# Attention over a graph with residual and layer norm, one core: x also comes transposed from DRAM

**Profile.** One profiled execution on the slowest core, in us unless ns is written; L12 is line 12 of the kernel. 1 busy time (PEld: TensorE's weight loads), 2 busy tenths in 40 slices (PEclk: granted clock), 3 DMA queues, 4 the chain that ended last, 5 costly groups with the idle time before them and its releaser, 6 DMA issues.

```text
span 264.6 us, 5563 instructions
## 1 busy us (share of the span) xinstructions
PE 253.7 (96%) x1542; PEld 206.8 (78%) x1542; DVE 230.5 (87%) x607; ACT 214.0 (81%) x389; POOL 212.0 (80%) x282
## 2 busy tenths in 40 slices
PE   7978999999999999999999999999999999999991
PEld 6957787878878877887878778788878888788790
DVE  0989879996999989899899979899899978898665
ACT  4599979897898969888897978989699879878623
POOL 1356997978499998999888989999979999996553
PEclk9999999999999999999999999999999999999997
DMA  6999744264376852667547752947628558010104
GB/s 196 331 374 354 255 162 145 92 208 147 124 233 206 267 167 65 220 218 221 159 134 230 228 172 108 277 159 222 214 48 249 167 185 266 4 41 2 40 0 123
DMA packets 34438, 46.41 MB, mean 175 GB/s; under 512 B 1648, under 2 KB 26224, under 8 KB 34416
## 3 DMA queue, kind: packets, MB, share of 16 engines
q1 hardware_dynamic: 34272, 46.14, 54.7%
q10 hardware_dynamic: 144, 0.00, 0.0%
HBM read 41.95 MB, written 4.19 MB: 174 GB/s over the span
## 4 chain that ended last, share of the span: by engine, by line
PE 91%; DVE 4%; ACT 2%; DMA 1%; issue 1%; POOL 0%; DVEq 0%; SPq 0%
PE turned L590 20%; PE S L566 18%; PE mix L617 15%; PE S L574 9%; PE mix L625 6%; PE mix L623 6%; PE mix L624 6%; PE aux L656 2%; PE aux L527 2%; PE S L617 1%; DMA x_turn<-in_x_dram 1%; DVE masked L891 1%; DVE leaky L866 1%; PE mix L514 1%; DVE probsT_lo L952 1%
## 5 line engine op out<-in xcount | busy, mean ns | idle before, releaser
L385 POOL TENSOR_SCALAR adj_sb<-adj_sb 128x1024 f32<-128x1024 int32 x64 | 78.5, 1226 | 20.0 <-DMA adj_sb<-in_adj_dram 8.7
L590 PE MATMUL turned<-ident,probs 128*128 128x128 f32 x512 | 76.7, 273 | 3.0 <-DVE probsT_lo L952 1.6
L590 PEld LDWEIGHTS turned<-ident,probs 128*128 128x128 f32 x512 | 61.3, 140 | 20.1 <-issue 7.4
L773 ACT ACTIVATE probs<-masked,negmax 128x1024 f32<-128x1024 f32 x64 | 74.4, 1162 | 1.5 <-DVE negmax L891 0.9
L765 ACT COPY leaky<-S 128x896 f32<-128x896 f32 (+7 forms) x63 | 40.4, 641 | 22.3 <-PE S L574 15.0
L952 DVE TENSOR_TENSOR probsT_lo<-turned,probsT_hi 128x512 fp32r<-128x512 f32 x64 | 43.9, 686 | 12.4 <-ACT probsT_hi L783 11.6
L866 DVE SCALAR_TENSOR_TENSOR leaky<-S,leaky 128x896 f32<-128x896 f32 (+7 forms) x63 | 45.7, 726 | 8.8 <-ACT leaky L765 8.8
L891 DVE CUSTOM_DVE_ANT_0 masked<-leaky,adj_sb,oldmin 128x896 f32<-128x896 f32 (+6 forms) x56 | 49.6, 886 | 1.3
L783 ACT CAST probsT_hi<-turned 128x512 fp32r<-128x512 f32 x64 | 38.6, 603 | 10.3 <-PE turned L590 9.9
L617 PE MATMUL mix<-probsT,x_sb 128*128 128x512 f32 x90 | 43.6, 593 | 0.0
L878 DVE CUSTOM_DVE_ANT_0 masked<-S,adj_sb 128x128 f32<-128x128 f32 (+6 forms) x56 | 38.0, 678 | 0.0
(11 more groups left out here) (93 smaller groups left out, 430.6 us busy)
## 6 DMA issues: line engine op xcount, KB each, us to landing
adj_sb<-in_adj_dram SPq DMA_DIRECT2D x31, 1024.0 KB, 5.3
x_sb<-in_x_dram SPq DMA_DIRECT2D x8, 512.0 KB, 6.3
out_dram<-normed SPq DMA_DIRECT2D x15, 256.0 KB, 5.4
x_turn<-in_x_dram SPq DMA_DIRECT2D x7, 512.0 KB, 3.8
adj_sb<-in_adj_dram SPq DMA_DIRECT2D x2, 512.0 KB, 5.6
x_turn<-in_x_dram SPq DMA_DIRECT2D x2, 256.0 KB, 3.3
out_dram<-normed SPq DMA_DIRECT2D x2, 128.0 KB, 2.1
a_sb<-in_L_gnn_a_dram SPq DMA_DIRECT2D x3, 0.5 KB, 5.9
```

The source lines that it names most:

```text
L385: nc.gpsimd.tensor_scalar(mask[:, t % RA], adj_sb[:, t % RA], -1.0, BIG, ALU.add, ALU.mult) \
L590: mm = nc.tensor.transpose(turned[:, half, k * P:(k + 1) * P], probs[:, t % 2, j * P:(j + 1) * P], ident[:])
L773: nc.scalar.activation(probs[:, t % 2], masked[:, t % 2], ACT.Exp, bias=negmax[:, c:c + 1], scale=-1.0, accum_out=rowsum[:, c:c + 1]).then ...
```

**Timings so far.**

| what | value |
|---|---|
| time, median of 3 runs | 267.25 us (266.69 to 267.58) |
| the profiled execution: its time, and its span | 266.85 us, 264.6 us |
| busy: TensorE, weight load, VectorE, ScalarE, GpSimd | 253.7, 206.8, 230.5, 214.0, 212.0 us |
| chain that ended last: TensorE, VectorE, ScalarE | 91%, 4%, 2% |
| granted TensorE clock, mean | 0.993 |

**Task.**

```python
def _edge_scores(h, a_k):
    e = jnp.einsum('bid,bjd->bij', h * a_k[:, 0], h)
    return jax.nn.leaky_relu(e, negative_slope=0.2)
scores = jnp.where(adj == 1, _edge_scores(h, a_0), NEG_INF)   # and 2, 3, 4 with a_1, a_2, a_3
alpha = jax.nn.softmax(scores, axis=-1)
x = _layernorm(x + jnp.einsum('bij,bjd->bid', alpha, h), axis=-1)   # h is x
```

**Change tried.**

`kernel()` hands the program a second copy of x, transposed by numpy to features by nodes. It is loaded in place of the x that TensorE turned (two buffers in place of one, a row of 1024 values per partition). TensorE's transposes of x go, in the prologue and in each batch; ScalarE and VectorE read `xT_sb` in SBUF where they read PSUM; ScalarE's pass for `u_sb` and GpSimd's subtraction go, and VectorE makes `u_lo` in one operation, a_0 * x - u_hi. The four parts are made in other steps of the batch than before (the constants at the top). The diff, without the renaming of semaphores:

```diff
+    U_HIGH, U_HIGH_FIRST = (0, 3), (2, 4)
+    U_LOW, U_LOW_FIRST = (1, 6), (4, 6)
+    H_SPLIT, H_SPLIT_FIRST = (2, 4), (3, 5)
...
-        u_sb = sb("u_sb", [P, HALF])
-        x_turn = sb("x_turn", [P, TB, D])
+        xT_sb = sb("xT_sb", [P, 2, N])
...
+        def halves_at(s, steady, first):
+
+            n, at = s // TB + 1, s % TB
+            steps_of = first if n == 1 else steady
+            return [(n, steps_of.index(at))] if at in steps_of and 1 <= n < B else []
...
             for half in range(2):
-                sp.dma_start(x_turn[:, half * G:(half + 1) * G], x_b[0][:, half * G:(half + 1) * G]) \
-                    .then_inc(x_first_loaded[half], 16)
+                cols = slice(half * HALF, (half + 1) * HALF)
+                sp.dma_start(xT_sb[:, 0, cols], xT[0][:, cols]).then_inc(xT_first_loaded[half], 16)
             sp.dma_start(adj_sb[:, 0, :], adj_p[0][:, 0]).then_inc(adj_first_loaded, 16)
             sp.dma_start(adj_sb[:, 1, :], adj_p[0][:, 1]).then_inc(adj_loaded[0], 16)
-            sp.wait_ge(xT_ready, 2)
-            sp.dma_start(x_turn[:], x_b[1]).then_inc(x_turn_loaded, 16)
             for q in range(1, RA // 2):
                 sp.dma_start(adj_sb[:, 2 * q:2 * q + 2, :], adj_p[q]).then_inc(adj_loaded[q], 16)
+                if q == 1:
+                    sp.dma_start(xT_sb[:, 1], xT[1]).then_inc(xT_loaded, 16)
                 if q < 3:
                     sp.dma_start(x_sb[:, q - 1], x_b[q - 1]).then_inc(x_loaded[q - 1], 16)
             for k, a in ((1, a_1), (2, a_2), (3, a_3)):
...
                 n = s // TB + 2
                 if s % TB == G and n < B:
 
-                    sp.wait_ge(xT_ready, due(r, 2 * BATCHES, 2 * n))
+                    sp.wait_ge(h_lo_ready, due(r, 2 * BATCHES, 2 * (n - 1)))
                     own_turn(sp, r, sp_turn)
-                    sp.dma_start(x_turn[:], x_b[index(r, BATCHES, n)]).then_inc(x_turn_loaded, 16)
+                    sp.wait_ge(u_lo_ready, due(r, 2 * BATCHES, 2 * (n - 2) + 1))
+                    if s == G:
+                        sp.wait_ge(first_u_lo_ready, 2)
+                    own_turn(sp, r, sp_turn)
+                    sp.dma_start(xT_sb[:, n % 2], xT[index(r, BATCHES, n)]).then_inc(xT_loaded, 16)
...
-            def split_low_u(r, n, half):
-
-                cols = slice(half * HALF, (half + 1) * HALF)
-                pool.wait_ge(u_ready, due(r, 2 * BATCHES, 2 * n + half - 1))
-                own_turn(pool, r, pool_turn)
-                nc.gpsimd.tensor_tensor(u_lo[:, n % 2, cols], u_sb[:], u_hi[:, n % 2, cols].bitcast(F32),
-                                        ALU.subtract).then_inc(u_lo_ready, 1)
...
-                for n, half in x_turned_in(s - 1 if s == G + 2 else s - 2):
-                    if s != G + 3:
-                        split_low_u(r, n, half)
...
-            def turn_x(r, s, n, half):
-
-                to = turned[:, half] if n == 0 else aux
-                if n == 0:
-                    pe.wait_ge(x_first_loaded[half], 16)
-                elif half == 0:
-                    pe.wait_ge(x_turn_loaded, due(r, 16 * BATCHES, 16 * n))
-                if s >= BACK + 2:
-
-                    pe.wait_ge(y_ready, due(r, PERIOD, s - (BACK + 2) + G))
-                for k in range(G):
-                    mm = nc.tensor.transpose(to[:, k * P:(k + 1) * P], x_turn[:, half * G + k, :], ident[:])
-                mm.then_inc(xT_ready, 1)
...
             def first_scores():
 
                 for half, done in ((0, first_S_ready), (1, S_ready)):
                     cols = slice(half * HALF, (half + 1) * HALF)
                     if half == 0:
+                        pe.wait_ge(u_hi_ready, 1)
+                        pe.wait_ge(first_h_left_ready, 1)
+                    else:
                         pe.wait_ge(h_hi_ready, 1)
-                    else:
-                        pe.wait_ge(first_h_right_ready, 1)
...
+                    pe.wait_ge(first_u_lo_ready, 2)
+                elif t == G:
                     pe.wait_ge(u_lo_ready, 1)
-                elif t == G:
-                    pe.wait_ge(u_lo_ready, 2)
                 elif J == 0:
                     pe.wait_ge(h_lo_ready, due(r, 2 * BATCHES, 2 * (t // TB) + 2))
-                    pe.wait_ge(u_lo_ready, due(r, 2 * BATCHES, 2 * (t // TB) + 2))
+                    pe.wait_ge(u_lo_ready, due(r, 2 * BATCHES, 2 * (t // TB) + 1))
...
-                if t == 0:
-
-                    pe.wait_ge(u_lo_ready, 2)
...
-                for n, half in x_turned_in(BACK + G * g - 2):
-
-                    pe.wait_ge(u_ready, due(r, 2 * BATCHES, 2 * n + half - 1))
...
-            keep_busy(9)
-            turn_x(0, 0, 0, 0)
-            turn_x(0, 0, 0, 1)
-            keep_busy(6)
+            keep_busy(15)
...
-                for n, half in x_turned_in(s):
-                    turn_x(r, s, n, half)
...
             def high_h(r, n, half):
 
-                act.wait_ge(xT_ready, due(r, 2 * BATCHES, 2 * n + half + 1))
-                nc.scalar.copy(h_hi[:, n % 2, half * HALF:(half + 1) * HALF], turned[:, half] if n == 0 else aux[:]) \
-                    .then_inc(h_hi_ready, 1)
+                nc.scalar.copy(h_hi[:, n % 2, half * HALF:(half + 1) * HALF],
+                               xT_sb[:, n % 2, half * HALF:(half + 1) * HALF]).then_inc(h_hi_ready, 1)
 
             def high_u(r, n, half):
-                nc.scalar.mul(u_hi[:, n % 2, half * HALF:(half + 1) * HALF], turned[:, half] if n == 0 else aux[:],
-                              a_sb[:, 0:1]).then_inc(u_hi_ready, 1)
-
-            def whole_u(r, n, half):
-
-                act.wait_ge(u_lo_ready, due(r, 2 * BATCHES, 2 * n + half))
-                nc.scalar.mul(u_sb[:], aux[:], a_sb[:, 0:1]).then_inc(u_ready, 1)
+
+                if n >= 1 and half == 0:
+                    act.wait_ge(xT_loaded, due(r, 16 * BATCHES, 16 * n))
+                nc.scalar.mul(u_hi[:, n % 2, half * HALF:(half + 1) * HALF],
+                              xT_sb[:, n % 2, half * HALF:(half + 1) * HALF], a_sb[:, 0:1]).then_inc(u_hi_ready, 1)
...
             act.wait_ge(a_loaded, 16)
-            act.wait_ge(xT_ready, 1)
+            act.wait_ge(xT_first_loaded[0], 16)
             high_u(0, 0, 0)
-            high_h(0, 0, 0)
-            act.wait_ge(first_h_right_ready, 1)
+            act.wait_ge(xT_first_loaded[1], 16)
+            high_h(0, 0, 1)
             high_u(0, 0, 1)
...
-                for n, half in x_turned_in(s - 1):
-
-                    act.wait_ge(h_lo_ready, due(r, 2 * BATCHES, 2 * n + half + 1))
-                    high_u(r, n, half)
-                    whole_u(r, n, half)
                 if 0 <= s - TURN < T:
                     copy_turned(r, s - TURN, 0)
-                for n, half in x_turned_in(s):
+                for n, half in halves_at(s, U_HIGH, U_HIGH_FIRST):
+                    high_u(r, n, half)
+                for n, half in halves_at(s, H_SPLIT, H_SPLIT_FIRST):
                     high_h(r, n, half)
...
             def low_h(r, n, half):
                 cols = slice(half * HALF, (half + 1) * HALF)
-                nc.vector.tensor_tensor(h_lo[:, n % 2, cols], turned[:, half] if n == 0 else aux[:],
+                nc.vector.tensor_tensor(h_lo[:, n % 2, cols], xT_sb[:, n % 2, cols],
                                         h_hi[:, n % 2, cols].bitcast(F32), ALU.subtract).then_inc(h_lo_ready, 1)
 
-            def first_low_u(c0, c1, done):
-                nc.vector.scalar_tensor_tensor(out=u_lo[:, 0, c0:c1], scalar=a_sb[:, 0:1],
-                                               in0=turned[:, c0 // HALF, c0 % HALF:c0 % HALF + c1 - c0],
-                                               in1=u_hi[:, 0, c0:c1].bitcast(F32),
+            def low_u(n, c0, c1, done):
+                nc.vector.scalar_tensor_tensor(out=u_lo[:, n % 2, c0:c1], scalar=a_sb[:, 0:1],
+                                               in0=xT_sb[:, n % 2, c0:c1], in1=u_hi[:, n % 2, c0:c1].bitcast(F32),
                                                op0=ALU.mult, op1=ALU.subtract).then_inc(done, 1)
...
-            dve.wait_ge(xT_ready, 2)
-            nc.vector.tensor_copy(h_hi[:, 0, HALF:N], turned[:, 1]).then_inc(first_h_right_ready, 1)
+            dve.wait_ge(xT_first_loaded[0], 16)
+            nc.vector.tensor_copy(h_hi[:, 0, 0:HALF], xT_sb[:, 0, 0:HALF]).then_inc(first_h_left_ready, 1)
             dve.wait_ge(a_loaded, 16)
 
+            dve.wait_ge(u_hi_ready, 1)
+            low_u(0, 0, P, first_u_lo_ready)
+            dve.wait_ge(first_h_left_ready, 1)
+            low_h(0, 0, 0)
+            low_u(0, P, HALF, first_u_lo_ready)
+
             dve.wait_ge(h_hi_ready, 1)
-            first_low_u(0, P, first_u_lo_ready)
-            low_h(0, 0, 0)
-            dve.wait_ge(first_h_right_ready, 1)
-
-            dve.wait_ge(u_hi_ready, 2)
+            dve.wait_ge(xT_first_loaded[1], 16)
             low_h(0, 0, 1)
-            first_low_u(P, HALF, u_lo_ready)
```

(41 more changed lines are left out.)

**Predicted.** The prediction took TensorE to bound the kernel where the change acts. 267.25 - 3.5 (seven batches) - 1.5 (the start) = 262.25, say 262.3 us, between 259.2 and 266.2 us.

**Effect.** Change in run time: +1.5%.

The kernel after takes 271.42 us (271.19 to 271.53, 4 runs) against 267.41 us before (266.69 to 267.66, 4 runs). The ratio is 1.0153, with an interval of 1.0132 to 1.0175: it is slower, and the time lies above the predicted range. The profiled execution took 271.53 us, its span is 269.6 us (264.6 before).

The account below looks back on a forecast made before the run.

Parts of the forecast that it names:

- 14 x 0.44 = 6.2 us, if nothing else takes over: TensorE's chain in the batches: removing 14 turns of half an x tile, 0.44 us each, saves 6.2 us at most.
- Two in a batch add 1.4 us: VectorE in each batch: two added low parts of u, about 0.7 us each, bring it to 31.0 to 31.5 us.
- A batch of about 31.5 us in place of 32: Batch length with TensorE at 31.1 us and VectorE near it: 0.5 us less in each of seven batches, 3.5 us.
- the 0.5 us a batch: Net gain claimed for each of seven batches, 3.5 us in all.
- VectorE's waits for ScalarE: In the batches: waits for ScalarE's copies shrink as VectorE falls behind, but don't vanish; about 1 us in the slower case.
- 1.5 us stay: At the start: first product about 1.9 us earlier, some 0.5 us (a guess) given back in the first tiles.
- the 1.9 us forecast: At the start: without the first batch's eight turns, the first product comes about 1.9 us earlier.
- The strongest way to the other side: VectorE takes over at 32.4 us a batch, time near 268.6 us; chance of slower by over 0.3%: 0.07.

**Why the prediction was wrong.**

**The main cause.** VectorE took over from TensorE as the engine that sets the pace. The change gives it two operations more in a batch, the low parts of u (`u_lo`). They, and the low parts of h (`h_lo`), now read both operands in SBUF, and that makes them longer. VectorE's busy time went from 28.30 to 30.84 us a batch, while TensorE without the turns needs 29.7 us; the batches went from 30.6 to 31.35 us, and six batches make up all but 0.6 us of the 5.0 us that the span grew. With VectorE's low part of u of batches 1 to 7 left out, and the rest of the change kept, the kernel took 261.2 us, 0.974 of the time before, and TensorE was full again.

**"14 x 0.44 = 6.2 us, if nothing else takes over" held.** A turn is TensorE's transpose of half an x tile. In the run without the added operation a batch was 29.7 us, just 2 x 0.44 us less than before, and the whole time 0.026 less, 7.0 us with what the start gives. Before, this piece did stand in TensorE's unbroken chain.

**"Two in a batch add 1.4 us" is the step that failed.** This was the added load of VectorE. It got 2.5 us more. The operation's own length was sized well (0.74 us where nothing disturbs it, against 0.7 predicted), but the price came from a row in which one operand lay in PSUM, and waits for GpSimd were put at nothing. With both in SBUF the mean was 1.24 us, up to 1.75 us, and `h_lo` went from 0.68 to 0.90 us. The long ones stand beside a GpSimd operation that reads SBUF: a `u_lo` that began during GpSimd's subtraction `late_lo` ended 0.55 us after it. With an operand in PSUM instead they took 0.744 and 0.684 us, beside such an operation too; with GpSimd's splits left out (the high and low parts that it makes of x and of turned blocks) `u_lo` took 0.763 us. Two kernels with one more wait on VectorE, alike but for where this operand lies, took 269.9 and 278.2 us. The Trainium skill says this in "SBUF — State Buffer", section "Who interferes with whom": a VectorE instruction with two SBUF inputs contends with a GpSimd instruction that reads SBUF, and one with at most one SBUF input, outside VectorE's two-port modes, doesn't. These traces agree, with the lengths just given. The change turned `h_lo`, which had been of the second kind, into the first, and no line of the diff shows it but the name of the operand.

**"A batch of about 31.5 us in place of 32" rested on a wrong ruler.** The stretches read had been cut at 32 us, and a batch is 30.6 us; so the forecast put a load of VectorE that belongs to 32 us beside a number of turns that belongs to a batch. Over true batches VectorE was busy 28.3 us, and with the 1.4 us forecast 29.7 us: the very load that TensorE was left with. Between two engines as even as that there was no room for what was mis-sized, and by the next paragraph the 0.5 us a batch would not have come with the right size either.

**The batch isn't the larger of two loads.** The forecast gave VectorE's waits for ScalarE a share in words but hardly in the sum. With GpSimd's splits left out, VectorE was busy 29.65 us and TensorE needed 29.7 us, yet the batch took 31.14 us. In seven tiles TensorE waited for VectorE, 6.4 us in all, and in seven others VectorE for ScalarE's copy, 6.5 us. Nor does VectorE's load alone set the time. With `u_lo` made by ScalarE and GpSimd as before, VectorE was busy 28.4 us and the batch took 30.5 us; with it left out, VectorE was busy 28.4 us too and the batch took 29.7 us. So even with no operation added to VectorE (its `h_lo` still read both operands in SBUF), the 0.88 us of turns gained only 0.1 us a batch, and the cause of that isn't shown.

**"1.5 us stay", of what the start gains, missed.** The first `leaky` came 2.4 us earlier, more than the 1.9 us forecast, but the second batch began 0.3 us later than before. By the second tile the lead was 1.5 us, with VectorE waiting for ScalarE's copies. VectorE was the busiest engine of the first batch (25.6 of 29 us from 7 to 36 us), and got two added `u_lo` operations there (0.75 and 0.99 us) and one that had stood ahead of the first tile (0.74 us), beside a mask of 384 columns that took 1.83 us, of which 0.62 us is its undisturbed length.

**The strongest way to the other side** was this one, VectorE as the limit, near 268.6 us, with a chance of only 0.07 for a slower kernel. It had the right engine and a part of the reason: it added 1.0 us a batch of VectorE's waits for ScalarE, where VectorE stood idle 0.5 us (31.35 less 30.84), and had no waits for GpSimd.

**What stays open** is how the cost of the added operations, some 11 us, divides into their own length and their waits. Moving one operand to PSUM gained 0.9% with an added wait in the way, and 3.05% against the same wait alone; leaving out GpSimd's splits gained 1.3%. The added wait cost 2.2%, and about 0.9% of it (2.5 us) is a gap of VectorE, without a releaser, at the second pass of the program's loop; without the gap the kernel that reads PSUM would take some 267.4 us, an estimate (269.94 less 2.57), against 267.95 us of the kernel before beside it. What fills the gap isn't shown. The waits are not a fixed sum: when `u_lo` no longer waited, the masks waited more (11.4 us after, 14.7 us with PSUM read). Putting the low parts behind `probsT_lo`, the low part of the turned probabilities for which TensorE waits, gained nothing (272.9 us, ratio 1.0176 against 1.0153).

**What to carry to other kernels.**

Before moving work onto the second busiest engine, write both loads over the same true period (from one marked operation to its next), and ask for a margin: here two loads within 0.1 us of each other in 30 still lost 1.4 us a batch. When a change moves an operand from PSUM to SBUF, price the operation from a row with the same memories beside a busy GpSimd, and count the operations that turn into two-SBUF ones without being added. Work taken off the limiting engine is worth at most its length: 0.88 us a batch here with the next engine's added work left out, and 0.1 us with that work back on ScalarE and GpSimd. And when an experiment needs an added wait, measure the wait alone, and look in its trace for gaps that the kernel without it doesn't have.

**What the runs showed of the hardware.**

In the kernel after, a VectorE operation of 512 columns with two SBUF operands took from 0.68 to 1.53 us (`h_lo`) and from 0.74 to 1.75 us (`u_lo`); with one in PSUM, in the kernel that reads it there, the fourteen of each lay within 0.02 us of 0.68 and 0.74 us. GpSimd pays as well: its subtraction `x_lo` of 640 columns went from 1.61 to 1.81 us on the mean, and took 1.67 us where VectorE's low parts read PSUM.

In the two kernels with an added wait on VectorE, and in no other, VectorE stood idle for 2.57 and 2.54 us without a releaser as the program's loop began its second pass.

In the kernel after, as the table of stretches shows, TensorE was busy 1.13 and 0.82 us in the two stretches of 2 us from 14 to 18 us, waiting for VectorE, and its granted clock fell from 1.00 to 0.50 (1.2 in place of 2.4 GHz):

```profile
14.00:16.00 2.00, 1.13 (x9) 0.69 (x8) 1.86 (x5) 2.00 (x4) 1.42 (x1) 1.00 1.03 372
16.00:18.00 2.00, 0.82 (x8) 0.58 (x7) 2.00 (x4) 2.00 (x4) 0.38 (x1) 0.97 1.14 344
18.00:20.00 2.00, 2.00 (x8) 1.60 (x8) 1.85 (x6) 1.91 (x5) 0.77 (x2) 0.50 1.07 372
```

That matters little: the run of the kernel after with a mean clock of 0.997 took 271.19 us, those with 0.989 took 271.40 to 271.53 us.
